# A selective-scan image block: another bank, another table order, one more state on VectorE

## The diff under test

The wide layer of the FFN (`H_ps`, `gelu`) writes Y and Xb in turn, so two parts may be under way. The gate's SiLU (`z_silu`, with `z_ps`) moves from the end of the phase to beside the convolution's. The B rows for VectorE are made by TensorE transposes of columns of `bc` straight into Y; they were products with the transposed tile `bcT`. `bc` has two buffers. State 10 moves from GpSimd to VectorE. The job lists of all engines are ordered anew, the start too: the first image is loaded ahead of the weights, and ScalarE's exp rates come first. The lists of GpSimd and the epilogues, also reordered, are left out here.

```diff
-VECTOR_STATES = (0, 1, 2, 3, 8, 9)
+VECTOR_STATES = (0, 1, 2, 3, 8, 9, 10)
+ROWS_OF = ((0, 1), (2, 3), (8, 9), (10,))
...
-        bc = sb("bc", [P, LT, 2 * STATES])
+        bc = sb("bc", [P, 2, LT, 2 * STATES])
...
             def prologue():
+                load_colours(0)
                 load_taps()
                 load_halo_taps()
-                load_colours(0)
                 load_halo(0)
                 load_channels()
                 load_halo(1)
+                load_halo(2)
+                load_colours(1)
+                load_colours(2)
+                rows_out(0)
                 load_mixer()
-                load_colours(1)
-                rows_out(0)
-                load_colours(2)
...
             def load_weights():
+                act.wait_ge(S["x_in0"], PER_PARITY["x_in0"])
...
             def bcT_copy(i):
                 wait(act, "bcT_ps", i, 1)
                 wait(act, "bc_out", i - 1, 16)
-                wait(act, "row_ps", i - 1, PER["row_ps"])
                 act.activation(bcT[:, :], Xb[0:2 * STATES, 0:TOK], ACT.Copy).then_inc(S["bcT"], 1)
...
             def gelu(i, a):
                 wait(act, "H_ps", i, a + 1)
-                act.activation(Hs[:, 2 * a:2 * a + 2, :], Y[:, :].rearrange("p (t w) -> p t w", t=2),
+                act.activation(Hs[:, 2 * a:2 * a + 2, :], (Y, Xb)[a % 2][:, :].rearrange("p (t w) -> p t w", t=2),
                                ACT.Gelu_apprx_tanh).then_inc(S["H"], 1)
...
                 load_weights()
-                weight_abs(0)
-                weight_abs(1)
-                weight_abs(2)
-                weight_abs(3)
-                weight_sign(0)
-                weight_sign(1)
-                weight_copy(0)
-                weight_sign(2)
-                weight_sign(3)
+                act.preload_act_table_set("natural_log_exp_and_others")
+                rates()
                 gray(0)
                 abs_edge(0, 0)
+                weight_abs(0)
+                centre(0, 0)
                 abs_edge(0, 1)
...
                 decay(p, 6, 0)
                 decay(p, 6, 1)
                 act.preload_act_table_set("silu_and_others")
+                z_silu(p, 0)
                 x_silu(p + 1, 0)
                 x_silu(p + 1, 1)
+                z_silu(p, 1)
                 act.preload_act_table_set("natural_log_exp_and_others")
                 decay(p, 7, 0)
...
                 pT_copy(p - 1)
-                xqT_copy(p + 1, 1)
                 decay(p, 10, 0)
-                decay(p, 10, 1)
                 act.preload_act_table_set("gelu_apprx_tanh_and_others")
                 gelu(p - 1, 0)
+                gelu(p - 1, 1)
                 act.preload_act_table_set("natural_log_exp_and_others")
+                decay(p, 10, 1)
+                decay(p, 11, 0)
                 dt_rstd(p + 1)
-                decay(p, 11, 0)
-                decay(p, 11, 1)
                 act.preload_act_table_set("gelu_apprx_tanh_and_others")
-                gelu(p - 1, 1)
-                bcT_copy(p + 1)
-                dtT_copy(p + 1)
                 gelu(p - 1, 2)
-                softplus_abs(p + 1, 0)
                 gelu(p - 1, 3)
                 act.preload_act_table_set("natural_log_exp_and_others")
+                decay(p, 11, 1)
                 decay(p, 12, 0)
-                softplus_abs(p + 1, 1)
                 decay(p, 12, 1)
+                dtT_copy(p + 1)
+                bcT_copy(p + 1)
                 decay(p, 13, 0)
                 decay(p, 13, 1)
...
-                act.preload_act_table_set("silu_and_others")
-                z_silu(p, 0)
-                z_silu(p, 1)
                 gray(p + 2)
-                act.preload_act_table_set("natural_log_exp_and_others")
...
             def b_times_dx(i, n):
-                k = VECTOR_STATES.index(n)
                 g = STATES * i + n
+                at = next(rows.index(n) for rows in ROWS_OF if n in rows)
                 wait(dve, "dx", i, 1)
-                wait(dve, "row_ps", i, k // 2 + 1)
+                wait(dve, "row_ps", i, next(j for j, rows in enumerate(ROWS_OF) if n in rows) + 1)
                 wait(dve, "scan", 0, 2 * (g - RING + 1))
                 if i == 0:
                     dve.wait_ge(S["rings"], 1)
                 dve.tensor_tensor(BX[:, g % RING, :].rearrange("p (t w) -> p t w", t=ET), dx[:, i % 2, :, :],
-                                  Y[:, k % 2 * TOK:(k % 2 + 1) * TOK].unsqueeze(1).to_broadcast([P, ET, TOK]), ALU.mult
+                                  Y[:, at * TOK:(at + 1) * TOK].unsqueeze(1).to_broadcast([P, ET, TOK]), ALU.mult
                                   ).then_inc(S["bx_v"], 1)
...
+                h2_neg(p - 1)
                 scan(p, 7, 0)
+                scan(p, 7, 1)
                 x_amax(p + 1, 0)
                 x_amax(p + 1, 1)
-                h2_neg(p - 1)
-                b_times_dx(p, 8)
                 x_scale(p + 1)
-                b_times_dx(p, 9)
-                scan(p, 7, 1)
+                b_times_dx(p, 10)
                 scan(p, 8, 0)
                 scan(p, 8, 1)
                 scan(p, 9, 0)
                 scan(p, 9, 1)
+                scan(p, 10, 0)
...
-                    last = pe.matmul(Xb[:, lt * P:(lt + 1) * P], zsh[:, i % RING, lt:lt + 1].to_broadcast([P, P]),
-                                     eye_c[:, :], start=True, stop=True)
+                    last = transpose(Xb[:, lt * P:(lt + 1) * P], zsh[:, i % RING, lt:lt + 1].to_broadcast([P, P]),
+                                     eye_c[:, :])
...
             def bcT_ps(i):
                 wait(pe, "bc", i, 2)
-                for lt in range(LT):
-                    last = transpose(Xb[0:2 * STATES, lt * P:(lt + 1) * P], bc[:, lt, :], eye_c[:, :])
+                wait(pe, "H", i - 2, 4)
+                for lt in range(LT):
+                    last = transpose(Xb[0:2 * STATES, lt * P:(lt + 1) * P], bc[:, i % 2, lt, :], eye_c[:, :])
                 last.then_inc(S["bcT_ps"], 1)
 
             @of_image
@@ -1519,17 +1519,17 @@
             @of_image
             def b_row(i, n):
 
-                k = VECTOR_STATES.index(n)
-                wait(pe, "bcT", i, 1)
-                wait(pe, "bx_v", i, k)
+                rows = next(g for g in ROWS_OF if g[0] == n)
+                wait(pe, "bc", i, 2)
+                wait(pe, "bx_v", i, VECTOR_STATES.index(n))
                 if n == 0:
-                    wait(pe, "gz", i - 1, 2)
+                    wait(pe, "out", i - 2, 1)
                 if n == 8:
-                    wait(pe, "h2", i - 1, 2)
-                for e in range(2):
-                    m = VECTOR_STATES[k + e]
-                    last = pe.matmul(Y[:, e * TOK:(e + 1) * TOK], eye_c[0:2 * STATES, m:m + 1].to_broadcast([2 * STATES, P]),
-                                     bcT[:, :], start=True, stop=True)
+                    wait(pe, "gz", i, 2)
+                for e, m in enumerate(rows):
+                    for lt in range(LT):
+                        last = transpose(Y[:, e * TOK + lt * P:e * TOK + (lt + 1) * P],
+                                         bc[:, i % 2, lt, m:m + 1].to_broadcast([P, P]), eye_c[:, :])
                 last.then_inc(S["row_ps"], 1)
...
             def uqT_ps(i, lt):
                 wait(pe, "uq", i, lt + 1)
                 if lt == 0:
-                    wait(pe, "gz", i, 2)
                     if i + 1 < IMAGES:
                         wait(pe, "bx_v", i + 1, VECTOR_STATES.index(3) + 1)
+                    else:
+                        wait(pe, "out", i - 1, 1)
                 else:
                     wait(pe, "uqT", i, 1)
                 for et in range(ET):
@@ -1582,7 +1583,7 @@
             def n2T_ps(i):
                 wait(pe, "n2", i, 2)
                 if i + 1 < IMAGES:
-                    wait(pe, "bx_v", i + 1, VECTOR_STATES.index(9) + 1)
+                    wait(pe, "bx_v", i + 1, VECTOR_STATES.index(10) + 1)
                 for k in range(KT):
                     for lt in range(LT):
                         last = transpose(Y[:, k * TOK + lt * P:k * TOK + (lt + 1) * P], n2[:, lt, k * P:(k + 1) * P],
@@ -1604,11 +1605,16 @@
                     wait(pe, "pT", i, 1)
                     if i == 0:
                         pe.wait_ge(S["rows_one"], 3)
+                elif a == 1:
+                    if i + 2 < IMAGES:
+                        wait(pe, "xqT", i + 2, 2)
+                    else:
+                        wait(pe, "delta", IMAGES - 1, 2)
                 else:
-                    wait(pe, "H", i, a)
+                    wait(pe, "H", i, a - 1)
                 for e in range(2):
                     ft = 2 * a + e
-                    last = pe.matmul(Y[:, e * TOK:(e + 1) * TOK], V1s[:, ft * P:(ft + 1) * P], PTs[:, :], start=True,
+                    last = pe.matmul((Y, Xb)[a % 2][:, e * TOK:(e + 1) * TOK], V1s[:, ft * P:(ft + 1) * P], PTs[:, :], start=True,
```

(187 more changed lines are left out.)

95 lines of the change are left out of this document (42 added, 53 removed).

## What the kernel has to compute

```python
h = edge(x)                                   # grey, 2 Scharr filters, abs, sum / 2
# mixer, on layernorm(h); bitlinear = rmsnorm, 8-bit rounding, sign weights
xi, z = split(bitlinear(n, W_in))             # 512 + 512 channels
xs = silu(causal_conv4(xi) + conv_b)
dBC = bitlinear(xs, W_x)                      # 64 (dt) + 16 (B) + 16 (C)
delta = softplus(bitlinear(dBC[:, :64], W_dt))
hs[t] = exp(delta * A[n]) * hs[t-1] + delta * B[n] * xs     # 16 states n
y = sum_n hs * C[n] + D * xs
h = h + bitlinear(silu(z) * y, W_out)
# FFN, on layernorm(h): ranks 256 -> 64 -> 1024 -> 64 -> 256
h = h + (gelu((n @ U1) @ V1 + b1) @ U2) @ V2 + b2
```

## Where the time went without the edit

| | |
|---|---|
| median of 3 runs | 664.45 us (663.97 to 669.14) |
| profiled execution, device time | 664.39 us |
| profiled execution, span | 662.6 us |
| PE busy | 523.8 us, 79% |
| VectorE (DVE) busy | 497.5 us, 75% |
| ScalarE (ACT) busy | 504.9 us, 76% |
| GpSimd (POOL) busy | 514.1 us, 78% |

### One profiled run, no edit

One profiled execution on the slowest core, in us unless ns is written; L12 is line 12 of the kernel. 1 busy time (PEld: TensorE's weight loads), 2 busy tenths in 40 slices (PEclk: granted clock), 3 DMA queues, 4 the chain that ended last, 5 costly groups with the idle time before them and its releaser, 6 DMA issues. The chain is left out here.

```text
span 662.6 us, 8488 instructions
## 1 busy us (share of the span) xinstructions
PE 523.8 (79%) x2820; PEld 409.2 (62%) x2820; DVE 497.5 (75%) x855; ACT 504.9 (76%) x1074; POOL 514.1 (78%) x242
## 2 busy tenths in 40 slices
PE   0876895699789878988988888997899786668656
PEld 0654774478557756776667766785678554645423
DVE  5523789699968996799689986999689968793510
ACT  4354579778987898879897998789878987567541
POOL 0600689997998799869996999789987999999500
PEclk9985997799899998899799988998999996676856
DMA  6303500150025002500232004100410014000000
GB/s 167 88 1 112 193 0 1 70 189 1 0 67 192 0 1 83 188 5 1 60 136 79 0 11 152 64 1 1 160 64 1 0 60 181 1 0 0 17 0 16
DMA packets 21854, 39.22 MB, mean 59 GB/s; under 512 B 5593, under 2 KB 15226, under 8 KB 21811
## 3 DMA queue, kind: packets, MB, share of 16 engines
q1 hardware_dynamic: 19859, 36.78, 16.1%
q10 hardware_dynamic: 1952, 1.90, 0.9%
HBM read 36.32 MB, written 2.36 MB: 58 GB/s over the span
## 5 line engine op out<-in xcount | busy, mean ns | idle before, releaser
L1193 DVE TENSOR_TENSOR_SCAN hs<-dA,BX 128x512 f32<-128x512 f32 x256 | 296.4, 1206 | 74.7 <-ACT dA L665 53.3
L358 POOL TENSOR_TENSOR hs<-hs,Cb 128x1024 f32<-128x1024 f32 x128 | 298.9, 2356 | 19.8 <-DVE hs L1193 19.5
L665 ACT ACTIVATE dA<-delta,A 128x255 f32<-128x255 f32 x512 | 214.8, 464 | 23.3 <-DVE hs L1193 21.2
L347 POOL TENSOR_TENSOR BX<-dx,Bb 128x1024 f32<-128x1024 f32 x80 | 187.6, 2358 | 34.1 <-DVE hs L1193 34.0
L1356 PE MATMUL y_ps<-eye_c,hs 128*128 128x128 f32 x1024 | 149.1, 299 | 17.2 <-POOL hs L358 17.0
L1356 PEld LDWEIGHTS y_ps<-eye_c,hs 128*128 128x128 f32 x1024 | 131.2, 156 | 36.8 <-POOL hs L358 23.3
L1177 DVE TENSOR_TENSOR BX<-dx,Y 128x1024 f32<-128x1024 f32 x48 | 58.0, 1214 | 5.1 <-issue 2.4
L1611 PE MATMUL Y<-PTs,V1s 65*128 65x256 f32 x128 | 45.2, 485 | 15.3 <-ACT Hs L640 10.6
L335 POOL TENSOR_TENSOR dx<-xs,delta 128x1024 f32<-128x1024 f32 x8 | 18.9, 2357 | 38.6 <-DVE delta L1113 38.6
L1611 PEld LDWEIGHTS Y<-PTs,V1s 65*128 65x128 f32 x128 | 26.1, 227 | 29.8 <-ACT Hs L640 19.8
L1401 PE MATMUL Xb<-ximg,grey_i 128*128 128x256 f32 x96 | 32.2, 505 | 5.5 <-DVE delta L1113 5.5
(11 more groups left out here) (192 smaller groups left out, 829.1 us busy)
## 6 DMA issues: line engine op xcount, KB each, us to landing
Cb<-bc_dram SPq DMA_DIRECT2D x32, 512.0 KB, 4.8
ximg<-in_x_dram SPq DMA_DIRECT2D x16, 384.0 KB, 4.0
Bb<-bc_dram SPq DMA_DIRECT2D x8, 768.0 KB, 5.4
Bb<-bc_dram SPq DMA_DIRECT2D x8, 512.0 KB, 4.6
out_dram<-h SPq DMA_DIRECT2D x8, 256.0 KB, 2.3
Cb<-in_L_attn_W_in_dram ACTq DMA_DIRECT2D x1, 1024.0 KB, 6.6
BX<-in_L_attn_W_out_dram ACTq DMA_DIRECT2D x1, 512.0 KB, 10.6
xhalo<-in_x_dram SPq DMA_DIRECT2D x16, 6.0 KB
```

What stands on the lines that cost most here:

```text
L347: pool.tensor_tensor(BX[:, g % RING, :].rearrange("p (t w) -> p t w", t=ET), dx[:, i % 2, :, :], Bb[:, k, :].unsqueeze(1).to_broadcast([P, ...
L358: pool.tensor_tensor(part, part, Cb[:, n, :].unsqueeze(1).to_broadcast([P, ET, TOK]), ALU.mult).then_inc(S["hc_done"], 1)
L665: last = act.activation(dA[:, q % BANKS, e * TOK + 1:(e + 1) * TOK], delta[:, i % 2, et, 1:], ACT.Exp, scale=A[:, et, n:n + 1])
L1193: dve.tensor_tensor_scan(hs[:, g % RING, part], dA[:, q % BANKS, :], BX[:, g % RING, part], 0.0, ALU.mult, ALU.add).then_inc(S["scan"], 1)
```

## Timing with the edit

New time over old: 0.9453, so faster.

The changed kernel takes 630.6 us (median of 4 runs, 628.48 to 630.82); the kernel before, on the same chip, takes 666.6 us (663.97 to 669.14). The ratio is 0.9453, with a 95% interval of 0.9401 to 0.9505: 5.5% faster.

What follows compares the result with a forecast made beforehand. No engine was taken as saturated; waits handed on from ScalarE's serial list set the pace. Net 2.5 us a turn, some 19 us over seven and a half turns, plus 3 us at the start: 664.4 - 19 - 3 = 642 us, range 630 to 657.

Steps and rivals of the forecast that it cites:

- ScalarE's serial list is the start of the chain of waits: ScalarE's in-order work, cut by table loads and one-bank TensorE round trips, starts the waits; 53.3 us of scan idle awaits decays.
- Two banks save perhaps 0.5 us of waits a turn: In the FFN's wide layer, alternating two PSUM banks was to save perhaps 0.5 us of waits.
- Two loads go, 2.6 us a turn: On ScalarE, the gate's SiLU shares the convolution's table, so two of eight 1.283 us loads go each turn: 2.6 us.
- State 10's move costs 0.6 us a turn net: Moving one state takes 2.36 us off GpSimd and adds 1.21 us to VectorE each turn; 0.6 us counted as lost.
- The start shrinks by 3 us: The 66.4 us before GpSimd's first image may shrink by 3 us, as pixels are loaded first.
- The tail, counted as half a turn's saving: The end of the run is the half in seven and a half turns, at 2.5 us saved a turn.
- The rival, VectorE as the true limit and 674 us,: VectorE's in-order list limits; the seventh product adds 1.21 us in each of 8 turns; 0.07 for slower by over 1%.

## Looking back

### Why it was faster, and what the prediction had wrong

**The main cause** is the second bank of PSUM, the memory that TensorE writes, for the FFN's wide layer, with the GELUs in pairs around it. Put into the kernel before, with the order of the lists from the first GELU on and nothing else, it took 666.3 to 645.0 us, three fifths of the gain. With the bank alone taken out of the changed kernel, the whole gain was lost (669.6 us against 629.1 us).

The mechanism is a pause in a stream. ScalarE writes the decays into three banks and VectorE's scans use up one in 1.2 us, so three full banks carry 3.5 us; but they are partly used when the pause begins, and the first one takes ScalarE some 0.9 us to fill anew behind it. Before, a table load, three GELUs, two copies and a softplus step, with 1.6 us of waits for TensorE between them, and another load made a pause of 7.2 us, and VectorE stood 5.3 us. In pairs, a pause is load, two GELUs, load: 4.2 us, with a wait of 1.3 to 1.9 us. With one bank in the changed kernel, in two orders, pauses of 6.4 and 8.7 us cost 4.1 and 6.8 us. So a pause cost its length less 1.9 to 2.9 us. In the last image's chain each GELU after the first came 1.05 us sooner.

The prediction gave 642 us and a range of 630 to 657; 630.6 us lies at its lower end. It forecast a gain of 22 us; the gain was 36 us. Its steps:

- **"ScalarE's serial list is the start of the chain of waits": right, within a limit.** The waits for decays halved, 53.3 to 27.4 us. But two table loads put back, 2.6 us a turn, gave back only 1.5 us a turn, so ScalarE's time is passed on in part.
- **"Two banks save perhaps 0.5 us of waits a turn": this is the step that failed.** No row was given for it. ScalarE's own waits before GELUs came to 5.4 us from 180 to 480 us, about 1.2 us a turn, and the step left out what a long absence of ScalarE does to the scans behind three buffers. The bank with its paired GELUs, alone in the old kernel, saved 2.1 us a turn (467.1 against 481.6 us for seven).
- **"Two loads go, 2.6 us a turn": right event, size too large.** The loads did go, six a turn are left, and putting fourteen of them back, 18.0 us of loads, cost 11.4 us. The Trainium skill (ScalarE: Activation LUTs, "What ACT_TABLE_LOAD costs") gives 1283 ns for the load and with a drain 2.66 us for each switch. The load agrees with 1283 ns here; the drain does not show: a GELU ends at 374.33 us, the load runs 374.35 to 375.63 and the next decay begins at 375.64. The measurement decides: 1.29 us a switch.
- **"State 10's move costs 0.6 us a turn net": wrong in sign.** With it put back on GpSimd the changed kernel took 5.1 us more. The traces, of two executions 3.2 us apart, show little of it in the turns: 0.3 us each, with 2.1 us in the tail and 0.9 us less in the start. That VectorE took the 1.21 us in time it had spent waiting is likely, not shown.
- **"The start shrinks by 3 us": nearly right.** It shrank by 1.9 us, and by 3.8 us in a second trace of the changed kernel.
- **The tail, counted as half a turn's saving, was mis-sized.** Half a turn's saving is 1.3 us. The tail gave 9.4 us; the bank with its paired GELUs, alone in the kernel before, gave 6.2 us.
- **The rival, VectorE as the true limit and 674 us,** fell: VectorE's busy time rose by 6.6 us in all and the kernel got faster.

So turns were forecast 2.5 us shorter, from loads above all, and came out 3.2 us shorter, from the bank above all. That the total fell inside the range, by 0.6 us, is partly luck: the loads and the price of state 10 were taken too high and the bank and the tail too low, and these errors only in part made up for each other.

The sizes found by undoing are not shares of one sum. The loads are worth 11.4 us and state 10 5.1 us with two banks; with one bank both put back together cost nothing (669.2 against 672.0 us). Moving the gate's SiLU into the old lists lost 29 us, while the changed kernel contains the same move and takes 629 to 631 us. In the old lists with the two banks, VectorE's scans waited 24.5 us in five turns for state sums that stand behind the gate and the B rows in TensorE's list; in the changed kernel those waits are gone, with shorter B rows (0.62 us at full clock for 1.40 us at a granted 0.59) and two of VectorE's products in that place. That these make the move affordable is the likely reading; they were not put in one by one.

Of the 36 us the bank with its paired GELUs explains 21. How much of the 21 is the bank and how much the order was not separated in the old kernel; in the changed kernel the bank by itself carries 40.6 us, and neither order of the lists gains with one bank (669.6 and 672.0 us). As to the rest, how the other 15 split among loads, state 10, the B rows by transposes, the start and the order of the lists is open. In part the clock may stand in these numbers too: TensorE's mean granted clock over the seven turns was 0.94 before, 0.95 in the changed kernel, 0.97 with the bank and its order alone, and 0.91 and 0.90 with one bank in the changed kernel. It did not make the wait of 5.3 us: in the turn read, the clock was 1.00 from 394 to 402 us, while VectorE stood.

### What to carry to other kernels

When one engine feeds another through n buffers, look in its timeline for pauses in the feeding stream, and compare each with n times the consumer's step, less the time that the feeder needs to fill the first buffer again and less what the consumer has used up by then: what exceeds that is lost on the consumer, whatever the mean load says. Here n times the step was 3.5 us, and 1.9 to 2.9 us of each pause were covered. Break the longest pause first; a second PSUM bank that takes round trips out of it can be worth more than the waits that stand just before its instructions (1.2 us a turn here, 2.1 us gained, together with a new order). Work moved to save time elsewhere has to be checked for what stands behind it in the lists and in its bank: here a move that saved 2.6 us a turn on one engine cost 29 us in the old lists.

### What the runs showed of the hardware that was not expected

With the wide layer in one bank again and the order of before around it, TensorE fell to the lower of its two clock levels, 1.2 GHz, around that layer: the granted clock was 0.67, 0.50 and 0.69 in three windows of 6 us, and eight transposes took 1.93 us there against 1.04 us in other stretches of the same trace. In the window in which it fell the engine was busy 4.43 of 6 us and had stood 2.46 us for ScalarE's rounded activations. The changed kernel has that same wait (12.3 us in five turns in both), and from 356 to 392 us its clock stays at 1.00, so the wait is not enough to explain the fall. Nor is the fall a mark of one bank alone: the changed kernel has it beside the same layer in another turn (0.63 from 249 to 252 us). What made it is not shown. It does show that new lists can come with slower products as well, which no sum of durations from the faster kernel contains.
